# Attended values and row sums one step behind the scores instead of two, in a four-layer graph attention kernel

**Profile.** How to read it: one execution, slowest core, us unless ns; L and a number is a source line. 1 busy time by engine, 2 the same in 40 slices (tenths; PEclk the granted TensorE clock), 3 DMA queues, 4 the chain that set the end, 5 groups by cost and what they waited for, 6 DMA issues and landing times. The chain is left out here.

```text
span 6101.6 us, 78523 instructions
## 1 busy us (share of the span) xinstructions
PE 5284.8 (87%) x25344; PEld 2701.7 (44%) x25344; DVE 3759.2 (62%) x5492; ACT 2492.9 (41%) x2964; POOL 2634.6 (43%) x1373
## 2 busy tenths in 40 slices
PE   6888888888888897899999999878869989999996
PEld 3454444444444444344444444367734444344442
DVE  5746464546454542776766776557757767776773
ACT  2534343443434342243434444445514444444443
POOL 1424242424243342365555655610014655555556
PEclk7989898898989898799989999989969999998998
DMA  4223131313131210233232332133332222323230
GB/s 124 70 60 83 51 81 45 88 39 87 42 85 56 71 43 28 74 95 80 63 91 76 88 92 63 55 118 121 101 93 55 84 79 74 88 57 91 64 88 29
DMA packets 337309, 453.43 MB, mean 74 GB/s; under 512 B 65282, under 2 KB 229506, under 8 KB 336898
## 3 DMA queue, kind: packets, MB, share of 16 engines
q1 hardware_dynamic: 336898, 448.04, 26.3%
HBM read 225.59 MB, written 68.68 MB: 48 GB/s over the span
## 5 line engine op out<-in xcount | busy, mean ns | idle before, releaser
L1321 POOL TENSOR_TENSOR L_probs<-L_probs,L_edge_t 128x1024 f32<-128x1024 f32 x768 | 1876.0, 2443 | 2226.3 <-ACT L_probs L906 2207.1
L1075 DVE TENSOR_REDUCE L_max_part<-L_small 128x1 f32<-128x512 f32 x2880 | 1866.9, 684 | 1220.3 <-PE L_small L618 1187.8
L618 PE MATMUL L_small<-L_k_stack,L_q_stack 96*128 96x512 f32 (+1 forms) x2880 | 1332.4, 515 | 158.8 <-DVE L_max_part L1075 108.1
L906 ACT ACTIVATE L_probs<-L_big 128x1024 f32<-128x1024 f32 x768 | 786.2, 1024 | 1522.5 <-PE L_big L649 1521.4
L1120 DVE TENSOR_TENSOR L_probs<-L_big,L_edge_t 128x1024 f32<-128x1024 f32 x768 | 936.7, 1220 | 417.3 <-ACT L_big L906 411.1
L649 PE MATMUL L_big<-L_q_stack,L_k_stack 98*128 98x512 f32 (+1 forms) x3072 | 1004.5, 440 | 140.7 <-DVE L_probs L1120 62.4
L618 PEld LDWEIGHTS L_small<-L_k_stack,L_q_stack 96*128 96x128 f32 (+1 forms) x2880 | 552.1, 201 | 996.0 <-DVE L_max_part L1075 579.5
L663 PE MATMUL L_pv<-L_probs,L_v 128*32 128x512 f32 x6144 | 895.7, 657 | 0.3
L669 PE MATMUL L_rowsum<-L_probs,ones 128*32 128x512 f32 x6144 | 852.4, 628 | 0.0
L906 ACT ACTIVATE L_big<-L_big 128x1024 f32<-128x1024 f32 x768 | 782.4, 1019 | 31.1 <-PE L_big L649 30.7
L649 PEld LDWEIGHTS L_big<-L_q_stack,L_k_stack 98*128 98x128 f32 (+1 forms) x3072 | 590.8, 205 | 450.8 <-DVE L_probs L1120 160.5
(11 more groups left out here) (126 smaller groups left out, 4630.1 us busy)
## 6 DMA issues: line engine op xcount, KB each, us to landing
L_edge_t<-adj_turned SPq DMA_DIRECT2D x256, 256.0 KB, 5.1
L_q_stack<-L_split_hi SPq DMA_DIRECT2D x384, 128.0 KB, 2.4
L_k_stack<-L_split_hi SPq DMA_DIRECT2D x384, 128.0 KB, 2.5
L_adj<-in_adj SPq DMA_DIRECT2D x128, 256.0 KB, 3.0
adj_turned<-L_edge_t SPq DMA_DIRECT2D x128, 256.0 KB, 2.1
L_adj<-in_adj SPq DMA_DIRECT2D x64, 512.0 KB, 3.6
L_q_stack<-L_split_lo SPq DMA_DIRECT2D x192, 128.0 KB, 2.4
L_k_stack<-L_split_lo SPq DMA_DIRECT2D x192, 128.0 KB, 2.5
```

Source lines behind the costliest of these rows:

```text
L618: pe.matmul(tile[:, :], qs[g][0:k_max, h, c * P:(c + 1) * P], ks[g][0:k_max, h, mh * HALF:(mh + 1) * HALF], start=True, stop=True).then_in ...
L906: act.activation(out, tile[:, :], ACT.Exp).then_inc(exp_done, 1)
L1075: dve.tensor_reduce(max_part[:, h * NC + c, mh:mh + 1], tile[:, :], AX.X, ALU.max).then_inc(max_taken, 1)
L1321: pool.tensor_tensor(pr, pr, et[:, mc, None, nh * HALF:(nh + 1) * HALF].to_broadcast([P, 2, HALF]), ALU.mult).then_inc(probs_ready[0], 1)
```

**Starting point.**

| what | value |
| --- | --- |
| median of 3 runs | 6099.32 us (6096.24 to 6103.44) |
| profiled execution, its own time | 6103.35 us |
| its span | 6101.6 us |
| mean granted TensorE clock | 0.899 |
| TensorE matmul busy | 5284.8 us (87%) |
| VectorE busy | 3759.2 us (62%) |
| GpSimd busy | 2634.6 us (43%) |
| ScalarE busy | 2492.9 us (41%) |
| values (L663), busy and count | 895.7 us, 6144 |
| row sums (L669), busy and count | 852.4 us, 6144 |
| GpSimd weighing (L1321), mean of one | 2443 ns, 768 times |
| VectorE weighing (L1120), mean of one | 1220 ns, 768 times |

**Reference program.**

```python
Q = (x @ W_q + b_q).reshape(B, N, H, hd)      # K, V alike; B, N, H, hd = 8, 1024, 8, 32
scores = jnp.einsum('bihd,bjhd->bhij', Q, K) / jnp.sqrt(jnp.float32(hd))
scores = scores + (soul_bias + jnp.log(adjacency + EPS))[:, None, :, :]
attn = jax.nn.softmax(scores, axis=-1)
out = jnp.einsum('bhij,bjhd->bihd', attn, V).reshape(B, N, D)
return out + x
```

**Modification.** The constant LAG goes from 2 to 1. At step s TensorE issues the values and row sums of step s - 1, from step 1 on, and only those of step 15 stay behind the last step. ScalarE's copy of the first half's sums (`copy_pv`, issued at step NC + LAG - 1) moves with it from step 9 to step 8. The three slots of `probs` stay.

```diff
@@ -27,7 +27,7 @@
 
 STEPS = 2 * NC
 MAX_UNITS = GH * NC * 2
-LAG = 2
+LAG = 1
 P_SLOTS = 3
 DMA = 16
 
@@ -691,8 +691,6 @@
                         close_half(b - 1, CLOSE_STEPS.index(s))
                     for j in second:
                         do_job(b, j)
-                attend(b, g, STEPS - 2)
-                sum_probs(b, g, STEPS - 2)
                 if g == 1 and not last:
                     project_v(b + 1, 0)
                 attend(b, g, STEPS - 1)
```

**Estimate beforehand.** TensorE was taken to bound the long steady stretch of a phase (4.17 us steps); -23 -12 +8 +10 = -17, rounded to -19 for blocks filling idle time in L0's first phase: 6080 us, range 6045 to 6115.

**After the run.** The edit saved 0.64% of the run time.

The changed kernel took 6063.33 us (median of 5 runs, 6048.72 to 6069.91), the kernel before 6099.81 us in the same comparison (5 runs, 6096.24 to 6104.14): a ratio of 0.9936, 95% interval 0.9922 to 0.9951, or 30 to 48 us. (The ratios in this document are estimates from all runs, and can differ a little from the quotient of the medians.) The profiled execution of the changed kernel took 6063.33 us with a span of 6061.5 us; the mean granted clock rose from 0.899 to 0.910 (0.909 to 0.912 in the 5 runs; the kernel before had 0.896 to 0.901 in 23).

A forecast was written before the change was run, and what follows sets the result against it.

The forecast's parts named there:

- the ends are TensorE work where a batch ends: Batch ends: 14 in L1 and L3 return 2.14 us each, net -23 us; 8 in L0 about -1.5 each, -12.
- no gain in the middle of a batch: Mid-batch in L1 and L3: scores wait 1.05 us for row maxima, tail gives nothing; 16 phases cost +8 us.
- the price of step 1: Step 1 of a phase: the block fills 3.70 us to the steady 4.17, costing 0.47, or some 0.5 mid-batch.
- The rival named in the prediction: Step 1: block at low clock, step of 6.47 us, costs 2.8 us; +35 in 15 of 48 phases, 6115 us; slower 0.17.
- GpSimd late: L0: TensorE stalls 1.3 us for GpSimd's weighing, at most twice in 8 batches; +10 us with half absorbed.

**Why the prediction was right, and which of its terms were off.**

**The main cause.** The change takes one block of TensorE work (values and row sums, 1.7 to 2.1 us) out of the end of each of 48 phases and puts it into step 1 of the phase's 16 steps, where it is free. The kernel of before without the block at the ends took 6048.07 us beside 6101.43 (ratio 0.9916, 42 to 60 us less); with a block added to step 1 as well, 6044.97 us (0.9914). With a block added to step 1 alone the kernel took 6089.07 us (0.9986), no more than without it; added to step 4 it took 6174.47 us (1.0115). It is free in step 1 because the low clock then leaves step 2: before, the level of 1.2 GHz took 200 us of the 48 steps 2, in the changed kernel none, while step 1 had as much of it as before (169 and 170 us). The changed kernel's 0.9936 is the ends' gain, less some 10 to 15 us that the shorter distance seems to take back.

**Right: the ends are TensorE work where a batch ends.** The prediction put 2.14 us on each of 14 ends of L1 and L3 (30 us) and about 1.5, net of step 1, on 8 ends of L0 (12 us). With the block left out those ends were 28.9 and 14.7 us shorter. In the changed kernel's own trace they were 22 and 15 us shorter; L1's 7 ends gave only 7, with 10 us more at the low clock in them, but in a trace with L1 unchanged these ends were 7 us shorter too, so one trace doesn't price them. In the changed kernel a single block stands between the rows of maxima and the value projection; TensorE had no wait in which the second one could have hidden.

**Right, but rough: no gain in the middle of a batch.** The prediction gave nothing there, since the next scores wait for the rows of maxima. They do: that wait grew from 1.05 to 1.62 us in the phase shown. With the block left out, the 16 ends of L1 and L3 in the middle of a batch were 8 us shorter in all, half a microsecond each, and L0's 8 were 4 us shorter.

**Wrong: the price of step 1.** The prediction let the block fill step 1 from 3.70 us to the steady 4.17 and charged 0.47 us in 14 phases and 0.5 in 16 (about +15 us), with step 2 left as it was. Neither half is what happens. In the phase from which the price was read, step 1 grew to 6.27 us, at a granted clock of 0.73, between the levels of 1.2 and 2.4 GHz; and step 2, which had been 6.47 us at 0.74, ran at 1.00 and fell to 4.19. The sum of both went from 10.17 to 10.46 us with a block more in it, which by itself is near the price charged. But that phase had no low clock in step 1 before; 45 of the 48 phases had some. Over all phases step 1 grew by 85 us, 1.8 each, about the whole block, and step 2 shrank by 95; steps 0 to 2 together became 20 us shorter, where 15 us had been charged. In the phase shown VectorE was busy in all 3.70 us of step 1 before and TensorE in 3.07, and step 2 had the low clock, as it did in 47 of the 48 phases; with a block in step 1, in none. That is 200 us less at half speed, or 100 us of matmul work, more than the 83 us that 48 blocks of 1.72 us need. Over the whole span the low level fell from about 1233 to 1091 us, and to 1045 with the spare block in step 1 (mean clock 0.914 over 6074.9 us); with a block added to step 4 the mean clock stayed at 0.899.

**The rival named in the prediction was half right.** It said that the block in step 1 would run at the low clock in a step of 6.47 us and cost 2.8 us where it does (6115 us). The step came out so, 6.27 us. It left out that step 2 would then be rid of the low clock, which gives 2.3 us back in that phase.

**Shown, but not its price: GpSimd late.** The prediction read a stall of 1.3 us, twice in 8 batches of L0's first phase, +10 us. The changed kernel's trace has TensorE waiting 39.0 us in 36 waits for GpSimd's weighing (none of these in the list of before), among them 2.06 us in the batch from which the 1.3 was read, behind the input normalisation. That phase's steps 3 to 14 are 20 us longer in 8 batches; the low clock in them grew from 14 to 51 us, so that part of the 20 may be the clock behind the waits, which wasn't separated. But the distance of one step in that phase alone took 6094.00 us (0.9995, between 9 us faster and 3 slower), and everywhere but there 6058.66 us (0.9939, not to be told from the whole change). So the waits are shown and their effect on the total isn't; beside the kernel with as many blocks in the same places and a distance of two, the whole change is about 13 us slower, with intervals that overlap. Where L0's second phase finds time that offsets the first stays open.

**The sum.** -19 us forecast, -36 measured. In the two traces, 40 us apart, the ends gave 42 us, as forecast (30 and 12); steps 0 to 2 gave 20 where 15 were charged; steps 3 to 14 took 22 where 10 were charged to late GpSimd. So the time lies within the range partly by luck: an error of 35 us one way and one of 12 the other offset each other in part.

**What to carry to other kernels.**

A block of work that moves from the end of a pipelined phase to its start isn't moved for nothing: look at who paces the step that it leaves and the step that it enters. Here TensorE paced the first and waited for another engine in the second, but the waits alone didn't make the block free: step 1 grew by 1.8 us, and the step behind it gave that back because it was rid of the low clock. In the 10 phases in which a spare block in step 1 hardly shortened the time at the low clock, or not at all, steps 0 to 2 grew by 1.0 us on average. One step with TensorE saturated at full clock (step 4 here, +1.72 us) is enough to see that the same block is dear elsewhere. When a step is long because of a low clock, look at what the engine did in the step before it, since more work there can take the low clock out of the long step; and read the clock of several phases, as one phase here had it otherwise than most.

**What the runs showed of the hardware that was not expected.**

Added TensorE work shortened the time: 48 spare blocks in step 1 gave a ratio of 0.9986 (0.9978 to 0.9995), and the mean granted clock rose from 0.899 to 0.914. The step behind, with its instructions unchanged, went from 6.47 us at a mean clock of 0.74 to 4.15 us at 1.00 in one phase, and over all 48 phases from 200 us at the low level to none. The Trainium skill says in "TensorE: Matmul & The Clock Gate", Part 1, that the default state is throttled and that activity releases the throttle; the trace agrees, with the low level in the first steps of a phase, where TensorE waits, and 1.00 in step 3, where it has no idle time. Step 1 grew by 88 us over the 48 phases and step 2 shrank by 97, which is par and a little more; whether the rest of the 3 to 13 us comes from there too isn't settled.
